# A mixture-of-experts tower on one core: block 0's chain first in the preamble, the table stored in parts

## Chip, cores, metric

One Trainium2 chip, one core. The metric is device time in microseconds (us) of one launch; three runs of the kernel before gave 931.81 to 932.52, median 932.52.

## What is computed

8192 token ids (32 sequences of 256) pick rows of a 1250 x 128 table `pe`. Then one attention and one expert layer, each on a layer norm, each added to its input. Cut to what matters:

```python
h = pe[x]                                           # 32, 256, 128
h = h + attn(layernorm(h), W, b)                    # q, k, v; decayed causal attention in chunks of 2
n = layernorm(h)
probs = softmax(n @ Wg); top_p, _ = top_k(probs, 2) # 8 experts
top_p = top_p / sum(top_p)
for i in range(2):                                  # every expert, scaled by the i-th gate
    w_in = n * top_p[..., i:i+1]
    g = gelu(einsum('btd,edf->ebtf', w_in, W1) + b1)
    out = out + einsum('ebtf,efd->btd', g, W2) + sum(b2)
h = h + out
```

Everything is float32.

## The kernel before

The tokens are cut into 16 blocks of 512. Per block a "front" (gather of rows, attention, layer norm, gates) feeds a "body" of 32 chunks (8 experts x 4 pieces of 128 hidden units). Chunk c: PE computes z in three passes with w1 and x split in high and low parts (`hidden`, helper `passes`, L760 to L762) into one of four PSUM banks; DVE multiplies z by both gates (`scale`, L650); ACT applies gelu (L461); POOL adds the two halves (`add`, L369); PE multiplies by w2 and accumulates (`mix`, L855, LAG = 8 chunks behind). Every fourth chunk is split in high and low parts too (`s_low` on DVE, through `low`, L562). The front of block b + 1 is woven into the body of block b at chunk numbers written by hand (`PE_AT`, `DVE_AT`, `ACT_AT`, `POOL_AT`); every engine runs its list in that order, and semaphores are the only link between engines.

Layer norm, q, k and v depend on the id alone. So a preamble computes them once per id: for ten tiles of 125 ids (`tab_p`, `tab_tiles`) DVE normalises (`tab_normalise`), PE transposes (`tab_turn`) and multiplies (`tab_rows`, L887), ACT copies the first four tiles out (`tab_rows` on ACT, L503), on which POOL adds the bias (`add_bias`, L374), and DVE adds and copies the other six (`tab_late`, L689). Each tile has 512 columns: the embedding, q, k, v (`COLS_H`, then three of 128). SP stores it to DRAM (`table_d`), two tiles and two row parts (112 and 13 rows) at a time. From block 1 on POOL gathers each token's row from there (`gather`, L345, four per block, 128 rows each); it waits for all stores before the first one. Block 0 does not use the table: its rows come from `pe`, and its q, k, v are computed in the preamble.

In the preamble also: w1 and w2 are loaded by SP once block 0's rows are there, w1 is split (`w1_high` on ACT, L429; `w1_low` on DVE, L562, eight pieces each), and block 0's front runs to its gates: `att_seq`, `att_norm`, `attend`, `residual`, `statistics`, `moments`, `rstd_of` and `shift_of` on POOL, `normalise`, `x_turn`, `x_high`, `logit`, `top_two`, `exps` on POOL, `gates`. The first gates reach all partitions through PE (`spread_first_gates`, L833) and two ACT copies; later ones go through DRAM.

What sets the order around the change, on PE in the body of block 0:

```python
for c in range(CHUNKS):
    if c == 0:
        te.wait_ge(x_lo_ok, b + 1)
    hidden(b, par, c)
    ...
    if first(b) and c == 1:
        spread_first_gates()
    ...
    if front_left and c == PE_AT["q"] + first(b):    # 1 + 1
        q_turn(a, nxt)      # waits for the four gathers of block 1
    if front_left and c == PE_AT["k"] + first(b):    # 2 + 1
        k_turn(a, nxt)
```

SP's queue in the preamble: ids of block 0, the table's embeddings into SBUF, constants and small weights, then (after block 0's rows) w1, w2, the other ids (7680 of 4 bytes), the stores.

Of the kernel before, what the change touches and what calls it, by code (L numbers as in the profile page):

```python
# [79 lines left out]
WARM_UPS = 12  # L80
TAB_STORE = 2
TAB_PARTS = (slice(0, 112), slice(112, 125))

# [25 lines left out]
def build(nc, tok, pe, w_qkv, b_qkv, w_gate, w1, b1, w2, b2, between_d, within_d, ident_d, out, table_d, gate_d):  # L109
# [9 lines left out]
    with ctx:  # L119
# [5 lines left out]
        def sem(name):  # L125
            return ctx.enter_context(nc.semaphore(name))
# [76 lines left out]
        def both_slots(c):  # L203
# [24 lines left out]
        w1_hi_ok, w1_lo_ok = sem("w1_hi_ok"), sem("w1_lo_ok")  # L228
        warmed = sem("warmed")
        cols_psum, cols_ok, b2_ok, b2_twice_ok, pool_consts = (  # L230
            sem(n) for n in ("cols_psum", "cols_ok", "b2_ok", "b2_twice_ok", "pool_consts"))
# [47 lines left out]
        def _(sp):  # L279
# [15 lines left out]
            for half in TAB_HALVES:  # L295
                for part in TAB_PARTS:
# [13 lines left out]
                         w1.rearrange("e d f -> d e f")).then_inc(w1_in, 16)  # L310
            sp.dma_start(w2_sb[:], w2.rearrange("e (c f) d -> f (e c) d", f=P)).then_inc(w2_in, 16)
            sp.dma_start(ids[:, TILES:], tok_v[:, TILES:]).then_inc(ids_in, 16)
            for j in range(0, tab_tiles, TAB_STORE):
                if j < TAB_EARLY:
                    sp.wait_ge(tab_ok, j // TAB_STORE + 1)
                else:
                    sp.wait_ge(tab_late_ok, j - TAB_EARLY + TAB_STORE)
                for part in TAB_PARTS:
                    sp.dma_start(table_v[part, j:j + TAB_STORE, :], tab[part, j:j + TAB_STORE, :]
                                 ).then_inc(tab_stored, 16)  # L320
# [12 lines left out]
        def _(pool):  # L333
# [27 lines left out]
            def exps(a):  # L361
                pool.wait_ge(top_ok, a * TILES + TILES)
                pool.tensor_tensor(top_rel[:], top[:, :, 1], top[:, :, 0], ALU.subtract).then_inc(top_rel_ok, 1)
                pool.wait_ge(top_rel_ok, a + 1)
                pool.tensor_tensor(top_exp[:, 1], euler[:], top_rel[:], ALU.pow).then_inc(top_exp_ok, 1)
# [5 lines left out]
            def add_bias(j):  # L371
                pair = tab[:, j:j + TAB_STORE, D:]
                pool.wait_ge(tab_raw, j + TAB_STORE)
                pool.tensor_tensor(pair, pair, b_all[0:tab_p, :].rearrange("p (o d) -> p o d", o=1).broadcast_to(  # L374
                    [tab_p, TAB_STORE, 3 * D]), ALU.add).then_inc(tab_ok, 1)
# [18 lines left out]
            add_bias(0)  # L394
            add_bias(2)
            rstd_of(moments_ok, var_eps_ok, rstd_ok, 0)
            shift_of(0)
            exps(0)
            pool.wait_ge(ids_in, 16)
            take_ids(1)  # L400
            await_ids(1)
            pool.wait_ge(tab_stored, 16 * len(TAB_PARTS) * (tab_tiles // TAB_STORE))
            for t in range(TILES):
# [21 lines left out]
        def _(act):  # L425
            b1_col = cols[:, ROW_B1:ROW_B2]

            def round_off(dst, src, done):
                act.activation(dst, src, ACT.Copy).then_inc(done, 1)  # L429
# [5 lines left out]
            def normalise(a, par):  # L435
                act.wait_ge(shift_ok, a + 1)
                for t in range(TILES):
                    act.activation(xn[:, t, :], h_mid[:, par, t, :], ACT.Identity, bias=minus_shift[:, t:t + 1],  # L438
                                   scale=rstd[:, t:t + 1]).then_inc(normed, 1)

            def x_high(a, par):
                act.wait_ge(xT_psum, a + 1)
                round_off(x_hi[:, par, :], even[:], x_hi_ok)
                act.activation(xT[:], even[:], ACT.Copy).then_inc(xT_ok, 1)

# [54 lines left out]
            def tab_rows(tiles):  # L500
                for j in tiles:
                    act.wait_ge(tab_psum, j + 1)
                    act.activation(tab[:, j, D:], tab_bank(j)[0:tab_p, 0:3 * D], ACT.Copy).then_inc(tab_raw, 1)  # L503

            w1_high(range(0, 4))
            tab_rows(range(0, 4))
            w1_high(range(4, EXPERTS))
            tab_rows(range(4, TAB_EARLY))
            normalise(0, 0)
# [34 lines left out]
        def _(dve):  # L544
# [91 lines left out]
            def scale(b, par, c):  # L636
                if c == 0:
                    if first(b):
                        dve.wait_ge(first_gates_ok, TOPK)
                    else:  # L640
                        dve.wait_ge(gate_in, b * 16)
                dve.wait_ge(z_ok, b * CHUNKS + (c + 1))
                if not (first(b) and c < PART_SLOTS):
                    dve.wait_ge(s_ok, b * CHUNKS + (c - PART_SLOTS + 1))
                if first(b) and c == SUM_SLOTS - TAB_SLOTS:
                    dve.wait_ge(tab_stored, 16 * len(TAB_PARTS) * (tab_tiles // TAB_STORE))
                if not (first(b) and c < SUM_SLOTS):
                    dve.wait_ge(mixed, b * CHUNKS + (c - SUM_SLOTS + 1))
                both = z[c % ZBUFS][:].rearrange("p (o n) -> p o n", o=1).broadcast_to([P, TOPK, BLK])
                dve.tensor_tensor(both_slots(c), both, gate_all[:, par], ALU.mult).then_inc(zs_ok, 1)  # L650
# [50 lines left out]
            att_norm(0)  # L701
            w1_low(range(0, 4))
            residual(0, 0)
            statistics(0, 0)
            await_statistics(0)
            moments(moments_ok)
            tab_late(range(TAB_EARLY, TAB_EARLY + 2))
            tab_late(range(TAB_EARLY + 2, tab_tiles))
            w1_low(range(4, 6))
            low(x_lo[:, 0], even[:], x_hi[:, 0], xT_ok, 1, x_lo_ok)  # L710
            w1_low(range(6, EXPERTS))
            await_logits(0)
            top_two(0)
            low(w2_lo[:], w2_sb[:, SPLIT_CHUNKS.start:SPLIT_CHUNKS.stop:SPLIT_CHUNKS.step, :], w2_hi[:], w2_hi_ok, 1, w2_lo_ok)
            gates(0)

# [40 lines left out]
        def _(te):  # L757
# [49 lines left out]
            def x_turn(a):  # L807
                if not first(a, 2):
                    te.wait_ge(o_ok, a - 1)
                te.wait_ge(normed, a * TILES + TILES)  # L810
                turn(even, lambda t: xn[:, t, :], xT_psum)
# [80 lines left out]
            turn(even, lambda t: xn[:, t, :], row_xT_psum)  # L892
            keep_warm(8)

# [9 lines left out]
            score(0, 1)  # L904
            tab_turn(1)
            tab_turn(2)
            te.wait_ge(v_ok, 1)
            tab_rows(range(0, 4))
            attend(0, 0)
            tab_rows(range(4, tab_tiles))  # L910
            x_turn(0)
            logit(0)
            te.wait_ge(w1_lo_ok, EXPERTS)

            def body(b, par, rows_left=True, front_left=True):
                a, nxt = b + 1, 1 - par
                for c in range(CHUNKS):
                    if c == 0:
                        te.wait_ge(x_lo_ok, b + 1)
                    hidden(b, par, c)  # L920
                    if c >= LAG:
# [3 lines left out]
                    elif not first(b):  # L925
                        mix(b - 1, nxt, CHUNKS + c - LAG)
                    if first(b) and c == 1:
                        spread_first_gates()
# [48 lines left out]
```

## Time and profile before

| | us |
|---|---|
| median of 3 runs | 932.52 (931.81 to 932.52) |
| the profiled execution | 931.66 |
| its span in the profile | 929.8 |
| PE, DVE busy | 897.7, 882.5 |
| POOL, ACT busy | 794.8, 709.6 |
| first scale of block 0 (DVE, L650) | at 47.32 |

Times below are from the span's start. A busy engine is one with an instruction in flight; for PE, whose matmuls overlap and whose ends are modelled, busy is not the same as at its peak. The granted clock (PEclk) is 1.00 at TensorE's 2.4 GHz level and 0.50 at the 1.2 GHz level. A line can be a helper's (L562 serves w1_low, x_lo, w2_lo and s_low; L767 every transposition of four tiles), so the tile names tell them apart; `w_raw` and `w_hi` stand for w1's tiles, and `w_raw` also for what later lives in w1_raw's room: the spread gates, yT and o.

### The profile page before, as it was taken

To read this page: it belongs to the slowest core of one execution; us is meant where nothing else is said; L and a number is where in the kernel's file an instruction comes from. 1 tells how busy PE (TensorE), PEld (TensorE's weight loads), DVE (VectorE), ACT (ScalarE), POOL (GpSimd) and SP (SyncE) were. 2 spreads that over 40 slices of the span, in tenths; PEclk is the share of its full clock that TensorE was granted. 3 is DMA by queue.
4 is the path that set the end of the run, shared out by engine and by line. 5 is a ranking of instruction groups with operands and counts; after the bars stand their busy time and mean duration, and the time that the engine had idled before them with its cause. 6 is when DMAs were issued, how large, how long until landed. Compare 5 with 4: busy or idle time off the path is not lost.

```text
span 929.8 us, 12936 instructions
## 1 busy us (share of the span) xinstructions
PE 897.7 (97%) x3502; PEld 606.4 (65%) x3502; DVE 882.5 (95%) x1261; ACT 709.6 (76%) x820; POOL 794.8 (85%) x703
## 2 busy tenths in 40 slices
PE   6688999999999999999999999999999999999998
PEld 5465666666666676666666666666766666666664
DVE  5789999999999999999999999999999999999995
ACT  2366868788786877878687887869788786888885
POOL 3477989989898998989899898989989898888985
PEclk9788999999999999999999999999999999999999
DMA  7720110201101010110101011010101101000000
GB/s 231 147 66 12 29 51 24 57 2 45 35 25 56 23 56 0 46 34 23 57 23 39 18 36 43 24 56 23 34 23 35 45 23 56 23 1 12 23 12 12
DMA packets 29140, 36.79 MB, mean 40 GB/s; under 512 B 10349, under 2 KB 20593, under 8 KB 29090
## 3 DMA queue, kind: packets, MB, share of 16 engines
q1 hardware_dynamic: 24162, 20.30, 7.6%
q0 software_dynamic: 4928, 15.99, 6.2%
q14 instruction: 39, 0.32, 0.1%
q8 instruction: 11, 0.18, 0.1%
HBM read 29.47 MB, written 6.82 MB: 39 GB/s over the span
## 4 chain that ended last, share of the span: by engine, by line
PE 51%; POOL 18%; DVE 16%; issue 12%; DMA 1%; DVEq 1%; POOLq 0%; ACT 0%
PE acc L855 20%; POOL ring L369 15%; DVE ring L650 8%; PE z L760 7%; PE z L762 7%; PE z L761 7%; DVE s_lo L562 2%; PE acc L762 2%; PE acc L761 2%; PE acc L760 2%; POOL rows L345 1%; PE even L767 1%; DVE stats L547 1%; DVE w_lo L562 1%; POOL rstd L353 1%
## 5 line engine op out<-in xcount | busy, mean ns | idle before, releaser
L369 POOL TENSOR_TENSOR ring<-ring 128x512 f32<-128x512 f32 x512 | 673.6, 1336 | 64.0 <-ACT ring L461 60.2
L461 ACT ACTIVATE ring<-ring,cols 128x1024 f32<-128x1024 f32 x512 | 576.3, 1146 | 175.3 <-DVE ring L650 172.7
L650 DVE TENSOR_TENSOR ring<-z,w_raw 128x1024 f32<-128x1024 f32 x512 | 601.6, 1211 | 16.7 <-PE z L762 7.9
L855 PE MATMUL acc<-ring,w_sb 128*128 128x512 f32 x768 | 393.2, 594 | 0.0
L760 PE MATMUL z<-x_hi,w_hi 128*128 128x512 f32 x512 | 314.3, 614 | 8.1 <-DVE ring L650 7.1
L762 PE MATMUL z<-x_hi,w_lo 128*128 128x512 f32 x512 | 204.0, 399 | 0.0
L761 PE MATMUL z<-x_lo,w_hi 128*128 128x512 f32 x512 | 203.4, 397 | 0.0
L562 DVE TENSOR_TENSOR s_lo<-ring,s_hi 128x512 fp32r<-128x512 f32 x128 | 168.8, 1319 | 0.6 <-ACT s_hi L429 0.5
L855 PEld LDWEIGHTS acc<-ring,w_sb 128*128 128x128 f32 x768 | 145.4, 189 | 35.7 <-issue 1.7
L760 PEld LDWEIGHTS z<-x_hi,w_hi 128*128 128x128 f32 x512 | 98.1, 192 | 86.3 <-issue 55.0
L761 PEld LDWEIGHTS z<-x_lo,w_hi 128*128 128x128 f32 x512 | 98.3, 192 | 62.9 <-issue 56.3
L762 PEld LDWEIGHTS z<-x_hi,w_lo 128*128 128x128 f32 x512 | 97.2, 190 | 22.9
L429 ACT ACTIVATE s_hi<-ring 128x512 fp32r<-128x512 f32 x128 | 78.8, 616 | 2.1 <-PE acc L762 2.0
L345 POOL DMA_INDIRECT rows<-row_q_k_v_by_id,ids_now x60 | 62.4, 1040 | 10.0 <-issue 7.5
L760 PE MATMUL acc<-s_hi,w_hi 128*128 128x512 f32 x128 | 51.1, 399 | 1.9 <-DVE s_lo L562 1.9
L762 PE MATMUL acc<-s_hi,w_lo 128*128 128x512 f32 x128 | 51.1, 399 | 0.0
L761 PE MATMUL acc<-s_lo,w_hi 128*128 128x512 f32 x128 | 50.9, 398 | 0.0
L438 ACT ACTIVATE xn<-h_mid,minus_shift,rstd 128x128 f32<-128x128 f32 x64 | 26.2, 480 | 5.5 <-POOL minus_shift L359 5.5
L760 PEld LDWEIGHTS acc<-s_hi,w_hi 128*128 128x128 f32 x128 | 24.0, 188 | 8.4 <-DVE s_lo L562 2.3
L761 PEld LDWEIGHTS acc<-s_lo,w_hi 128*128 128x128 f32 x128 | 24.1, 188 | 6.2 <-issue 0.5
L762 PEld LDWEIGHTS acc<-s_hi,w_lo 128*128 128x128 f32 x128 | 24.0, 187 | 5.4
L351 POOL TENSOR_TENSOR var_eps<-mean_var,eps 128x4 f32<-128x4 f32 x17 | 3.4, 202 | 25.5 <-DVE mean_var L558 25.5
(112 smaller groups left out, 556.1 us busy)
## 6 DMA issues: line engine op xcount, KB each, us to landing
w_raw<-gate_by_token SPq DMA_DIRECT2D x15, 512.0 KB, 3.7
out_h<-w_raw SPq DMA_DIRECT2D x16, 256.0 KB, 2.6
row_q_k_v_by_id<-ring SPq DMA_DIRECT2D x5, 448.0 KB
w_raw<-in_L_ffn_W SPq DMA_DIRECT2D x1, 2048.0 KB, 8.4
rows<-row_q_k_v_by_id,ids_now POOLq DMA_INDIRECT x60, 3.4
ring<-in_L_tok_pe SPq DMA_DIRECT2D x2, 280.0 KB
row_q_k_v_by_id<-ring SPq DMA_DIRECT2D x5, 52.0 KB
gate_by_token<-gate_rows SPq DMA_DIRECT2D x15, 4.0 KB
```

The lines of the kernel that those rows point to most:

```text
L345: pool.indirect_dma_start(out=dst, out_offset=None, in_=table, in_offset=bass.IndirectOffsetOnAxis(ap=ids_now[:, t:t + 1], axis=0)).then_i ...
L353: pool.tensor_tensor(rstd[:], var_eps[:], minus_half[:, 0:TILES], ALU.pow).then_inc(rstd_ok, 1)
L369: pool.tensor_tensor(sum_slot(c), sum_slot(c), part_slot(c), ALU.add).then_inc(s_ok, 1)
L429: act.activation(dst, src, ACT.Copy).then_inc(done, 1)
L438: act.activation(xn[:, t, :], h_mid[:, par, t, :], ACT.Identity, bias=minus_shift[:, t:t + 1], scale=rstd[:, t:t + 1]).then_inc(normed, 1)
L461: act.activation(both_slots(c), both_slots(c), ACT.Gelu, bias=b1_col[:, c:c + 1]).then_inc(g_ok, 1)
L562: dve.tensor_tensor(dst, full, hi.bitcast(F32), ALU.subtract).then_inc(done, 1)
L650: dve.tensor_tensor(both_slots(c), both, gate_all[:, par], ALU.mult).then_inc(zs_ok, 1)
L760: te.matmul(psum, w_hi, m_hi, start=start, stop=False)
L761: te.matmul(psum, w_hi, m_lo, start=False, stop=False)
L762: return te.matmul(psum, w_lo, m_hi, start=False, stop=stop)
L855: mm = te.matmul(acc[par][:], w2_sb[:, c, :], sum_slot(c), **ends)
```

## The change

- Table: its embeddings go from `pe` to `table_d` in one DRAM-to-DRAM copy, on SP behind w2 and ahead of the other ids. The stores carry only q, k and v (1536 bytes a row in place of 2048), in the order of tiles 0, 4, 6, 2, 8. `tab_stored` is awaited for 11 transfers in place of 10.
- Preamble on PE: keep_warm(8) goes, tab_turn(1) and (2) take its place; attend stands before the fourth table tile; x_turn also waits for `row_half_normed`; the wait for all of w1_lo becomes one per expert inside block 0's body. spread_first_gates moves from c == 1 to c == 3.
- On DVE: one w1_low ahead of h_mid in place of four, the others later; DVE normalises two of block 0's four tiles itself after waiting for POOL's rstd; it forms top_rel in POOL's place; the gates come before the last two w1_low and w2_lo.
- On ACT: table tiles 0, 1, then one w1_high, tiles 2, 3, then seven; two tiles of normalise; xT ahead of x_hi.
- On POOL: add_bias(2) after block 0's shift; exps(0) only takes the power.

The diff, with little around it:

```diff
--- before.py
+++ after.py
@@ -79,6 +79,8 @@
 TAB_STORE = 2
+TAB_STORE_ORDER = (0, 4, 6, 2, 8)
+TAB_STORES = 1 + len(TAB_STORE_ORDER) * 2
@@ -227,6 +229,7 @@
         warmed = sem("warmed")
+        row_half_normed = sem("row_half_normed")
@@ -309,14 +312,15 @@
             sp.dma_start(w2_sb[:], w2.rearrange("e (c f) d -> f (e c) d", f=P)).then_inc(w2_in, 16)
+            sp.dma_start(table_d[:, COLS_H], pe).then_inc(tab_stored, 16)
             sp.dma_start(ids[:, TILES:], tok_v[:, TILES:]).then_inc(ids_in, 16)
-            for j in range(0, tab_tiles, TAB_STORE):
+            for j in TAB_STORE_ORDER:
                 for part in TAB_PARTS:
-                    sp.dma_start(table_v[part, j:j + TAB_STORE, :], tab[part, j:j + TAB_STORE, :]
+                    sp.dma_start(table_v[part, j:j + TAB_STORE, D:], tab[part, j:j + TAB_STORE, D:]
@@ -359,8 +363,9 @@
             def exps(a):
-                pool.wait_ge(top_ok, a * TILES + TILES)
-                pool.tensor_tensor(top_rel[:], top[:, :, 1], top[:, :, 0], ALU.subtract).then_inc(top_rel_ok, 1)
+                if not first(a):
+                    pool.wait_ge(top_ok, a * TILES + TILES)
+                    pool.tensor_tensor(top_rel[:], top[:, :, 1], top[:, :, 0], ALU.subtract).then_inc(top_rel_ok, 1)
@@ -392,14 +397,14 @@
             add_bias(0)
-            add_bias(2)
             shift_of(0)
+            add_bias(2)
             await_ids(1)
-            pool.wait_ge(tab_stored, 16 * len(TAB_PARTS) * (tab_tiles // TAB_STORE))
+            pool.wait_ge(tab_stored, 16 * TAB_STORES)
@@ -434,14 +439,18 @@
                 act.wait_ge(shift_ok, a + 1)
-                for t in range(TILES):
+                for t in range(TILES // 2 if first(a) else TILES):
                 act.wait_ge(xT_psum, a + 1)
-                round_off(x_hi[:, par, :], even[:], x_hi_ok)
-                act.activation(xT[:], even[:], ACT.Copy).then_inc(xT_ok, 1)
+                if first(a):
+                    act.activation(xT[:], even[:], ACT.Copy).then_inc(xT_ok, 1)
+                    round_off(x_hi[:, par, :], even[:], x_hi_ok)
+                else:
+                    round_off(x_hi[:, par, :], even[:], x_hi_ok)
+                    act.activation(xT[:], even[:], ACT.Copy).then_inc(xT_ok, 1)
@@ -502,10 +511,10 @@
 
-            w1_high(range(0, 4))
-            tab_rows(range(0, 4))
-            w1_high(range(4, EXPERTS))
-            tab_rows(range(4, TAB_EARLY))
+            tab_rows(range(0, 2))
+            w1_high(range(0, 1))
+            tab_rows(range(2, TAB_EARLY))
+            w1_high(range(1, EXPERTS))
@@ -643,7 +652,7 @@
                 if first(b) and c == SUM_SLOTS - TAB_SLOTS:
-                    dve.wait_ge(tab_stored, 16 * len(TAB_PARTS) * (tab_tiles // TAB_STORE))
+                    dve.wait_ge(tab_stored, 16 * TAB_STORES)
@@ -699,20 +708,28 @@
             att_norm(0)
-            w1_low(range(0, 4))
+            w1_low(range(0, 1))
             tab_late(range(TAB_EARLY, TAB_EARLY + 2))
+            dve.wait_ge(rstd_ok, 1)
+            for t in range(TILES // 2, TILES):
+                dve.tensor_scalar(xn[:, t, :], h_mid[:, 0, t, :], mean_var[:, t, 0:1], rstd[:, t:t + 1],
+                                  ALU.subtract, ALU.mult).then_inc(row_half_normed, 1)
             tab_late(range(TAB_EARLY + 2, tab_tiles))
-            w1_low(range(4, 6))
-            low(x_lo[:, 0], even[:], x_hi[:, 0], xT_ok, 1, x_lo_ok)
-            w1_low(range(6, EXPERTS))
+            w1_low(range(1, 3))
+            low(x_lo[:, 0], even[:], x_hi[:, 0], x_hi_ok, 1, x_lo_ok)
+            w1_low(range(3, 4))
             top_two(0)
+            dve.wait_ge(top_ok, TILES)
+            dve.tensor_tensor(top_rel[:], top[:, :, 1], top[:, :, 0], ALU.subtract).then_inc(top_rel_ok, 1)
+            w1_low(range(4, 6))
+            gates(0)
+            w1_low(range(6, EXPERTS))
             low(w2_lo[:], w2_sb[:, SPLIT_CHUNKS.start:SPLIT_CHUNKS.stop:SPLIT_CHUNKS.step, :], w2_hi[:], w2_hi_ok, 1, w2_lo_ok)
-            gates(0)
@@ -807,7 +824,7 @@
                     te.wait_ge(o_ok, a - 1)
-                te.wait_ge(normed, a * TILES + TILES)
+                te.wait_ge(normed, a * TILES + TILES // 2)
@@ -890,7 +907,8 @@
             turn(even, lambda t: xn[:, t, :], row_xT_psum)
-            keep_warm(8)
+            tab_turn(1)
+            tab_turn(2)
@@ -902,21 +920,21 @@
             score(0, 1)
-            tab_turn(1)
-            tab_turn(2)
             te.wait_ge(v_ok, 1)
-            tab_rows(range(0, 4))
+            tab_rows(range(0, TAB_BANKS))
             attend(0, 0)
-            tab_rows(range(4, tab_tiles))
+            tab_rows(range(TAB_BANKS, tab_tiles))
+            te.wait_ge(row_half_normed, TILES // 2)
             logit(0)
-            te.wait_ge(w1_lo_ok, EXPERTS)
                         te.wait_ge(x_lo_ok, b + 1)
+                    if first(b) and c % (CHUNKS // EXPERTS) == 0:
+                        te.wait_ge(w1_lo_ok, c * EXPERTS // CHUNKS + 1)
@@ -924,7 +942,7 @@
                         mix(b - 1, nxt, CHUNKS + c - LAG)
-                    if first(b) and c == 1:
+                    if first(b) and c == ZBUFS - 1:
                         if front_left:
```

## Rows read from the trace of the kernel before

**Rows 1.** Page of the whole run, part 1: engine busy us (share of the span) xinstructions.

```profile
span 929.8 us, 12936 instructions
...
PE 897.7 (97%) x3502; PEld 606.4 (65%) x3502; DVE 882.5 (95%) x1261; ACT 709.6 (76%) x820; POOL 794.8 (85%) x703
```

**Rows 2.** Chain of waits that ended last, 0 to 90 us: start us, us, what.

```profile
39.97 0.31 DVE top L605 x4
40.35 1.10 POOL top_rel L363
...
42.97 1.06 POOL rows L345
...
46.85 3.79 DMA rows<-row_q_k_v_by_id,ids_now
50.69 1.11 PE even L767 x4
```

**Rows 3.** DVE in order of time: start us, us, operation [idle before <-releaser].

```profile
24.28 5.74 DVE L562 TENSOR_TENSOR w_lo<-w_raw,w_hi 128x512 fp32r<-128x512 f32 x4
...
36.89 1.28 DVE L562 TENSOR_TENSOR w_lo<-w_raw,w_hi 128x512 fp32r<-128x512 f32 x2
...
43.00 0.16 DVE L620 TENSOR_TENSOR gate<-top_exp,odd 128x8 f32<-128x8 f32 x1
47.32 3.49 DVE L650 TENSOR_TENSOR ring<-z,w_raw 128x1024 f32<-128x1024 f32 x3 [4.16 <-ACT w_raw L433]
53.12 1.23 DVE L650 TENSOR_TENSOR ring<-z,w_raw 128x1024 f32<-128x1024 f32 x1 [2.31 <-PE z L762]
...
56.40 1.53 DVE L562 TENSOR_TENSOR s_lo<-ring,s_hi 128x512 fp32r<-128x512 f32 x1
57.85 1.21 DVE L650 TENSOR_TENSOR ring<-z,w_raw 128x1024 f32<-128x1024 f32 x1
58.99 0.54 DVE L573 TENSOR_TENSOR att<-even,between 128x384 f32<-128x384 f32 x1
```

**Rows 4.** Stretches: us, length, busy PE, PEld, DVE, ACT, POOL, PEclk, share, GB/s.

```profile
18.00:25.00 7.00, 5.62 (x31) 3.98 (x30) 5.92 (x21) 3.92 (x10) 0.00 (x0) 1.00 1.06 288
25.00:29.00 4.00, 4.00 (x20) 2.58 (x19) 4.00 (x3) 3.03 (x7) 3.78 (x2) 1.00 1.47 18
29.00:40.00 11.00, 5.35 (x18) 3.32 (x18) 8.94 (x23) 3.68 (x7) 2.06 (x5) 0.81 0.75 233
...
50.00:56.00 6.00, 5.31 (x17) 4.43 (x18) 2.78 (x3) 4.63 (x6) 4.66 (x5) 0.50 0.00 1
```

**Rows 5.** DMA issues up to 60 us: tile, queue, KB each, median us to landing.

```profile
ids<-in_x SPq DMA_DIRECT2D x1, 30.0 KB, 19.6
...
w_sb<-in_L_ffn_W SPq DMA_DIRECT2D x1, 0.5 KB, 15.4
```

**Rows 6.** SP's queue in order of time, same columns as rows 3.

```profile
11.87 10.32 SPq L312 DMA_DIRECT2D ids<-in_x  x1
27.27 10.48 SPq L319 DMA_DIRECT2D row_q_k_v_by_id<-ring  x10
```

**Rows 7.** PE in order of time, same columns as rows 3.

```profile
14.78 1.95 PE L861 MATMUL acc<-ident 128*128 128x128 f32 x16
...
43.22 3.44 PE L833 MATMUL acc<-ident,gate 128*128 128x128 f32 x16 [0.26 <-DVE gate L620]
...
51.45 0.78 PE L760 MATMUL z<-x_hi,w_hi 128*128 128x512 f32 x1
...
52.88 1.05 PE L767 MATMUL odd<-ident,rows 128*128 128x128 f32 x4
```

**Rows 8.** ACT in order of time, same columns as rows 3.

```profile
33.80 1.65 ACT L438 ACTIVATE xn<-h_mid,minus_shift,rstd 128x128 f32<-128x128 f32 x4 [5.47 <-POOL minus_shift L359]
```

**Rows 9.** Tile s_lo, whole run: duration ns min/median/max.

```profile
L562 DVE TENSOR_TENSOR s_lo<-ring,s_hi x128: 680/1262/3593, 56.4 to 919.2; 128x512 fp32r<-128x512 f32 x128
```

**Rows 10.** POOL in order of time, same columns as rows 3.

```profile
69.92 4.99 POOL L369 TENSOR_TENSOR ring<-ring 128x512 f32<-128x512 f32 x4
```

## The prediction

> **What bounds the kernel now.** The page first: PE is busy 97% and DVE 95% of 929.8 us [rows 1]. Once block 0 has its gates the kernel is a full pipe, so nothing in the change is worth more than what it does to the start of that pipe. The chain of waits is read next, for the first 60 us: it says through whom the pipe starts. Top two values at 39.97, their difference and power on POOL from 40.35, then POOL's four gathers of block 1's rows from 42.97, the last landing at 50.64, and PE's q_turn (L767) on them at 50.69 [rows 2]. DVE's list shows the start itself: gate at 43.00, first scale (L650) at 47.32 after waiting for ACT's copies of the spread gates, three scales, then 2.31 us of waiting for PE, which stood in q_turn [rows 3]. From 57.85 DVE runs without a gap, to the first att_seq of block 1 at 58.99 and on [rows 3]. So 58.99 is my mark: scale 5 is done there, and a shift of this mark goes to the end, as no engine behind it has slack to take it back [rows 1].
>
> **The change, part by part.**
>
> *Preamble order.* On PE the eight filler matmuls of keep_warm(8) (two passes each; 1.95 us with the ends modelled, 1.79 on the chain) give way to six table transposes of about 0.8 us, so q, k, v and the attention of block 0 come 1.0 us earlier [rows 7]. On DVE four w1_low in a row (24.28, 5.74 us) become one, before h_mid: four took 1.43 us each while POOL added biases beside them; one alone costs 0.6 (two in 1.28 at 36.89), so h_mid, statistics and moments come about 5 us earlier with the 1.0 [rows 3]. The last POOL step before normalise ends at 33.80 now [rows 8]; it would end near 28.6, but ACT is still in w1_high(1..7) until about 29.4, an estimate (seven pieces of some 0.55 behind tab_rows(3), which waits for PE behind attend). Two tiles there cost half of 1.65 us [rows 8], the other two run on DVE meanwhile. DVE's new wait for rstd_ok has tab_late(6..9) and three w1_low queued behind it, and PE's tab_rows(9) and the stores wait for those; it lasts about 0.5 us. The rest (xT before x_hi, top_rel on DVE in 0.2 us where POOL took 0.3) adds or saves a few tenths. In sum: gate at about 36 instead of 43.00, seven us earlier. The per-expert waits for w1_lo and the move of w2_lo cost nothing: DVE is through with them at about 38, long before the pipe starts (below). If that cover went, each w1_low would cost 0.6.
>
> *Where these seven us go.* spread_first_gates moves from c == 1 to c == 3 on PE. q_turn for block 1 stands at c == 2 (PE_AT["q"] + 1) and PE works its list in order: now the spread gates, and with them ACT's copies and DVE's first scale, stand **behind** q_turn and the gathers. Before, only the fourth scale stood behind them. So the start of the pipe is set by the moment at which the gathers land, and the early gates wait on PE.
>
> *When the gathers land.* POOL has its power at about 35 and then waits for tab_stored. The stores' order on SP's queue sets that. The stretches: w2's 2 MB move until 25.0 at 288 GB/s; ids, 7680 elements of 4 bytes, hold the engines until 29.0 at 18 GB/s; only then the stores move, 2.56 MB at 233 GB/s with pauses until 40 [rows 4]. ids was issued at 11.87 and landed 19.6 us later, at 31.5 [rows 5, 6], and the first store, issued at 27.27 [rows 6], moved nothing before 29. The new copy goes in ahead of ids, so ids and every store move behind it, whatever the order in which the parts become ready. Terms:
> - w2 done, 25.0: unchanged, nothing ahead of it on SP changes.
> - Copy, 640 KB in 512-byte rows. No DRAM-to-DRAM copy is in the trace. From below, w2's rate (512-byte rows too, but one end in SBUF): 2.2 us. From above, twice the time at the stores' 233 GB/s, as DRAM is at both ends: 5.5. I take the middle, 3.9.
> - ids: 4.0.
> - Stores, now 1.92 MB: 6.7 us at 288 GB/s, up to 8.2 at 233. I take 6.7: all are issued when ids is through, without the pauses.
> - From last byte to semaphore: up to 2.5 (ids: 31.5 against 29.0), perhaps nothing; I take 1.4 (w2 was issued at about 11.0 and landed 15.4 later [rows 5], against 25.0).
>
> Sum: 41.0, bounds 37.9 and 45.2. Gathers from first start to landing: 50.64 - 42.97 = 7.7 [rows 2], and 0.3 to begin: landed at **49.0** (45.9 to 53.2).
>
> The page "DMA: Bandwidth & Descriptors" of the Trainium skill (section on why a DMA increments its semaphore by 16) says that a copy is split over the largest number up to 16 that divides its slowest dimension, here 10 of 1250 rows. By it and w2's rate per engine the copy would take an estimated 3.5 us on ten of the sixteen, and the sum would end 0.4 us earlier; no row of this trace shows such a copy.
>
> *From there to my mark.* q_turn to the next hidden: 51.45 - 50.69 = 0.76 [rows 2, 7]. Hidden(3) takes 52.88 - 51.45 = 1.43 [rows 7]. Spread to first scale: 47.32 - 43.22 = 4.10 [rows 3, 7]. Together 6.3 us, all at the granted clock of 0.50, the 1.2 GHz level, which PE showed for six us after its pause before q_turn [rows 4]; after a pause from about 36 to 49 it will again. First scale at **55.3** (52.2 to 59.5), eight us later than now. But four z banks are then full, so DVE runs without the 2.31 and its like: six scales at 1.13 and the first s_low with 1.45 (57.85 - 56.40) are 8.3 us [rows 3]. Mark at 63.6 (60.5 to 67.8) against 58.99: **4.6 us later** (1.5 to 8.8).
>
> *After the mark* I take nothing back. One thing is loose: an s_low took 3.59 us, the longest of 128, median 1.26 [rows 9]; it stood through four POOL adds in a row from 69.92 [rows 10]. POOL's thirteen adds of 1.25 [rows 10] and four gathers of 1.06 with 0.3 between [rows 2] up to there are about 22 us of work, and DVE with its banks full needs about as much, so I expect such a run again; gone, it would give 2.3.
>
> **Sum.** The profiled execution took 931.66 with a span of 929.8; plus 4.6 is 936.3. The median of the runs lies 0.9 above the profiled one, which gives 937.1; I say 937.0.
>
> **The rivals.**
> 1. *The mechanism above*, slower: for it, PE's order in the code and the six us of slow clock [rows 4]. Against it: the price hangs on the copy. With the copy at 5.5 and stores at 8.2 it is +8.8, 941.3. Chance 0.65 for slower by over 0.2%.
> 2. *Faster.* The gathers land at the lower end (45.9), and PE takes the 6.3 us at full clock, so some 2.6 less; mark 1.1 us earlier than now. With the long s_low gone as well, 3.4 less than now: 929.1. It decides from a landing before about 44.4 at the slow clock, or 47 at the full one. For it: DVE's three us of stalls between the first scales do go. Against it: the sum of four transfers on the same sixteen engines leaves little room. Chance 0.2.
> 3. *The DMA part does not do what it says*: the parts become ready early, but nothing leaves before ids is through, while the copy only moves bytes from the stores to a place ahead of them. Then table and gathers come as before, first scale at about 57, the banks full: mark later by 6, 938.5. It lies within rival 1's range and its chance.
> 4. *No change*: gathers land at about 45 to 46.5 and the full banks pay for it: 932.5. Chance 0.15.
>
> **How the numbers follow.** 0.2% of this kernel is 1.9 us, about what a measurement of it can tell from no change. Slower 0.65, same 0.15, faster 0.2. The range runs from 930.0 (leaving out the better half of rival 2, 0.1) to 941.5 (leaving out a copy that takes more than its upper bound, 0.1).
>
> **What would show it.** Right: gate on DVE near 36; PE idle from about 37 until q_turn; spread (L833's line) after q_turn and not before; first scale some 6 us behind the landing of the gathers; four or five scales then without a wait; copy and ids one after the other from 25 us on. Wrong: gathers landing before 45, or spread ahead of q_turn, or DVE idle between the first scales. If the gathers land at 49 and the end is still no later, the time was taken back within block 0, and the s_low rows and the granted clock up to 110 us would say where.

## The result, and the profile after

The changed kernel takes 939.67 us (939.12 to 940.26) where the kernel before took 932.52: a ratio of 1.0077 [1.006, 1.0095], slower, 7.2 us by the medians. The profiled executions differ by 940.23 - 931.66 = 8.6 us. The time lies in the range and on the side forecast. The way there was half another one: the start of the pipe moved nearly as forecast, but that costs half a microsecond at the end, and the other eight come from a thing that the prediction does not name.

The page of the changed kernel, part 1 (columns as in rows 1):

```profile
span 938.4 us, 12913 instructions
...
PE 896.0 (95%) x3486; PEld 603.5 (64%) x3486; DVE 878.1 (94%) x1264; ACT 709.0 (76%) x818; POOL 794.1 (85%) x702
```

Against [rows 1]: the span is 8.6 us longer, and PE, DVE and POOL are each busy a little less. No engine got more work; somebody waits. DVE carries out three operations more (1264 for 1261): two `normalise` and `top_rel`. That number matters later.

**The start.** Stretches of the changed kernel: us, length, busy PE, PEld, DVE, ACT, POOL (x instructions), PEclk, DMA share, GB/s.

```profile
12.00:19.00 7.00, 5.80 (x21) 3.30 (x21) 4.02 (x19) 2.15 (x5) 1.22 (x2) 0.76 0.98 333
19.00:25.00 6.00, 4.87 (x24) 3.21 (x22) 4.87 (x18) 2.56 (x6) 1.06 (x1) 1.00 1.06 291
25.00:28.00 3.00, 2.52 (x16) 2.12 (x17) 2.15 (x5) 0.24 (x1) 0.75 (x1) 1.00 0.94 227
28.00:32.00 4.00, 3.42 (x11) 1.57 (x10) 3.46 (x15) 4.00 (x9) 2.63 (x5) 1.00 1.10 25
32.00:40.00 8.00, 5.96 (x23) 3.75 (x22) 7.31 (x20) 2.68 (x5) 2.37 (x3) 0.79 0.81 242
48.00:53.00 5.00, 4.65 (x19) 4.36 (x20) 0.00 (x0) 0.51 (x1) 0.00 (x0) 0.50 0.00 0
...
62.40:69.40 7.00, 7.00 (x22) 5.31 (x21) 6.69 (x21) 4.09 (x5) 6.67 (x6) 0.69 0.27 75
76.40:83.40 7.00, 7.00 (x26) 4.53 (x25) 6.97 (x15) 5.12 (x8) 6.68 (x9) 1.00 0.01 5
```

From 25 us the transfers follow one another: the copy to 28 (about 3.0 us, at 227 GB/s), ids to 32 (4.0 us, 25 GB/s), the stores to about 39.4 (the 242 GB/s of that row hold an idle end). The 48 to 53 row shows PE at a granted clock of 0.50, the 1.2 GHz level, while it carries `q_turn` and the spread of the gates. The chain of waits, from the last store to the first scale (start us, us, what):

```profile
37.07 3.03 DMA row_q_k_v_by_id<-ring
...
40.87 1.06 POOL rows L349
...
44.74 3.56 DMA rows<-row_q_k_v_by_id,ids_now
48.35 1.11 PE even L784 x4
...
50.75 2.98 PE acc L850 x16
53.74 0.61 ACT w_raw L438
54.38 1.24 DVE ring L659
```

The last store is known at 40.10, the gathers land at 48.30, `q_turn` goes first, the spread of the gates (L850) second, and the first scale (L659) starts at 54.38. DVE's list, in the columns of [rows 3]:

```profile
38.31 0.16 DVE L629 TENSOR_TENSOR gate<-top_exp,odd 128x8 f32<-128x8 f32 x1
...
54.38 5.75 DVE L659 TENSOR_TENSOR ring<-z,w_raw 128x1024 f32<-128x1024 f32 x5 [13.56 <-ACT w_raw L438]
60.04 1.38 DVE L571 TENSOR_TENSOR s_lo<-ring,s_hi 128x512 fp32r<-128x512 f32 x1
61.35 1.21 DVE L659 TENSOR_TENSOR ring<-z,w_raw 128x1024 f32<-128x1024 f32 x1
62.48 0.54 DVE L582 TENSOR_TENSOR att<-even,between 128x384 f32<-128x384 f32 x1
...
76.56 0.68 DVE L571 TENSOR_TENSOR s_lo<-ring,s_hi 128x512 fp32r<-128x512 f32 x1
...
77.16 0.86 DVE L556 BATCH_NORM_STATS2 stats<-h_mid 128x6 f32<-128x128 f32 x4
...
88.04 0.69 DVE L571 TENSOR_TENSOR x_lo<-even,x_hi 128x512 fp32r<-128x512 f32 x1 [0.18 <-ACT xT L453]
...
91.75 1.22 DVE L659 TENSOR_TENSOR ring<-z,w_raw 128x1024 f32<-128x1024 f32 x1 [0.79 <-PE odd L835]
92.89 0.38 DVE L614 MAX8 top<-odd 128x8 f32<-128x8 f32 x4
...
267.38 3.47 DVE L659 TENSOR_TENSOR ring<-z,w_raw 128x1024 f32<-128x1024 f32 x3
272.95 1.23 DVE L659 TENSOR_TENSOR ring<-z,w_raw 128x1024 f32<-128x1024 f32 x1 [2.10 <-POOL ring L374]
```

The gates were ready at 38.31 (43.00 before, [rows 3]), and DVE, through with the preamble, waited 13.56 us for the first scale. From there five scales run without a wait. My mark, the first `att_seq` of block 1, is at 62.48 against 58.99 [rows 3]: 3.49 us later. The next rows follow this lag to the gates of block 1, and the last two belong to block 4, in the middle of the run, where a scale stands behind 2.10 us of idle time. The same places in the list of the kernel before:

```profile
71.87 3.59 DVE L562 TENSOR_TENSOR s_lo<-ring,s_hi 128x512 fp32r<-128x512 f32 x1
...
75.39 0.86 DVE L547 BATCH_NORM_STATS2 stats<-h_mid 128x6 f32<-128x128 f32 x4
...
87.02 0.69 DVE L562 TENSOR_TENSOR x_lo<-even,x_hi 128x512 fp32r<-128x512 f32 x1 [0.95 <-ACT xT L444]
...
91.21 1.23 DVE L650 TENSOR_TENSOR ring<-z,w_raw 128x1024 f32<-128x1024 f32 x1 [1.27 <-PE odd L818]
92.35 0.38 DVE L605 MAX8 top<-odd 128x8 f32<-128x8 f32 x4
...
266.73 4.60 DVE L650 TENSOR_TENSOR ring<-z,w_raw 128x1024 f32<-128x1024 f32 x4
271.26 1.04 DVE L562 TENSOR_TENSOR s_lo<-ring,s_hi 128x512 fp32r<-128x512 f32 x1
272.44 4.62 DVE L650 TENSOR_TENSOR ring<-z,w_raw 128x1024 f32<-128x1024 f32 x4
```

Read pair by pair, the lag of 3.49 is 77.16 - 75.39 = 1.77 at the statistics and 92.89 - 92.35 = 0.54 at the top values. The `s_low` ahead of the statistics took 3.59 us before and 0.68 after, 2.91 less; ahead of `x_lo` and of the scale before the top values DVE waited 0.95 and 1.27 us before, 0.18 and 0.79 after, 1.25 less. Against these, 1.2 us more were lost right behind the mark.

The time of an `s_low` hangs on POOL. Of the 128 in the kernel before, 6 took under 0.75 us, and each of the other 122 ended 0.55 to 0.56 us after the end of a POOL add; in the changed kernel it is 10 and 118. So an `s_low` that starts beside an add of POOL is done only behind it. The long one started at 71.87, and POOL's adds of [rows 10] ran without a gap to 74.91. In the changed kernel it started at 76.56, just ahead of an add at 76.60, and this time it was the add that took longer, 1.78 us in place of 1.28. Of the 1.2 us lost behind the mark, 0.81 are another such meeting: the `s_low` at 70.03 took 1.49 us, the same one at 66.15 before 0.68.

Two stretches of the kernel before bear on the two waits (columns as above):

```profile
72.90:79.90 7.00, 4.04 (x12) 2.29 (x11) 6.97 (x12) 2.35 (x3) 3.88 (x7) 0.78 0.00 0
79.90:86.90 7.00, 7.00 (x22) 4.28 (x21) 6.17 (x6) 6.37 (x12) 5.86 (x5) 0.73 0.01 2
```

While DVE stood in the long `s_low`, PE ran short of work (4.04 us busy of 7) and its granted clock fell below 1.00, to 0.78 and 0.73. In the changed kernel the clock was at 0.69 right behind the mark, in the stretch in which the 1.2 us were lost, and at 1.00 from 76 on (the last two rows of the stretches above). From 72 to 80 us it averaged 0.79 to 0.84 in all six kernels of this document that have an `s_low` of 3.58 to 3.60 us, and 1.00 in the eight that have none. That the clock made the two waits behind it is read from this coincidence alone. The 0.81 us are not the clock's: with it at 1.00 behind the mark (the change with 12 and with 40 memsets, below) that `s_low` took 1.88 and 1.86. In block 4 the scales of the kernel before run on without a break.

**Where the 8.6 us are.** SP issues the store of each block's output (`out_h`). The first issue and the distances from one to the next show where a block is longer:

| block | before | after |
|---|---|---|
| 0 (issued at) | 127.33 | 127.87 |
| 1, 2 | 54.70, 54.64 | 54.75, 54.69 |
| 3, 4 | 54.97, 54.69 | 56.57, 54.66 |
| 5, 6 | 54.73, 54.67 | 56.28, 54.69 |
| 7, 8 | 55.13, 54.71 | 56.64, 54.66 |
| 9, 10 | 54.71, 54.68 | 56.28, 54.67 |
| 11, 12 | 54.83, 54.66 | 56.53, 54.69 |
| 13, 14, 15 | 53.16, 49.53, 39.99 | 53.16, 49.56, 39.98 |

Two things stand there. By the end of block 0 only 0.54 of the 3.49 us is left. And five spacings, every second one, are 1.5 to 1.7 us longer, 7.93 in sum; 0.54 + 7.93 is nearly the whole difference. Every second block is one turn of the hardware loop over blocks 2 to 13, which holds two blocks: six turns, five returns to its head. The waits of DVE in the changed kernel (us in total, times, longest) show the same five:

```profile
DVE ring L659 <- POOL ring L374: 9.9, 5, 2.2
```

The row blames POOL. But of POOL's four adds ahead of 272.95 (267.06 to 272.39), the one that this scale waits for, four chunks back, ended at about 269.7 (the four took 5.33 us), while DVE's previous scale ended at 270.85. The semaphore had been there for over a microsecond when DVE stopped.

### The profile page after: what moved, and what is told of

Same layout as the page of the kernel before. It is cut to its first block, busy times and chain, and to the rows that moved or that the text cites. A ratio compares the mean times of both kernels' runs of the same rounds, so it can differ in the third digit from the quotient of the medians.

```text
span 938.4 us, 12913 instructions
## 1 busy us (share of the span) xinstructions
PE 896.0 (95%) x3486; PEld 603.5 (64%) x3486; DVE 878.1 (94%) x1264; ACT 709.0 (76%) x818; POOL 794.1 (85%) x702
## 4 chain that ended last, share of the span: by engine, by line
PE 51%; DVE 18%; POOL 15%; issue 13%; DMA 1%; ACT 1%; DVEq 1%; SPq 0%; POOLq 0%
PE acc L872 19%; POOL ring L374 12%; DVE ring L659 9%; PE z L777 7%; PE z L778 7%; PE z L779 7%; DVE s_lo L571 2%; PE acc L779 2%; PE acc L778 2%; PE acc L777 2%; PE even L784 1%; DVE stats L556 1%; POOL rows L349 1%; DVE h_mid L606 1%; PE odd L835 1%
## 5 line engine op out<-in xcount | busy, mean ns | idle before, releaser
L659 DVE TENSOR_TENSOR ring<-z,w_raw 128x1024 f32<-128x1024 f32 x512 | 601.9, 1211 | 30.5 <-ACT w_raw L438 13.6
L571 DVE TENSOR_TENSOR s_lo<-ring,s_hi 128x512 fp32r<-128x512 f32 x128 | 166.5, 1300 | 0.6 <-ACT s_hi L434 0.4
```

The lines of the kernel that those rows point to most:

```text
L571: dve.tensor_tensor(dst, full, hi.bitcast(F32), ALU.subtract).then_inc(done, 1)
```

## Experiments

Two theories of the five stalls. **P**: it is the place of DVE's loop in DVE's stream of instructions; the three instructions put ahead of the loop moved it. **D**: it is the order or the timing of the work that the change brought about, such as POOL adding later or a bank coming free later. P says that three small instructions, put into the kernel *before* in a pause of DVE, bring the stalls; D says that they change nothing. Ratios below are to the kernel before, timed beside each.

**The old kernel with three small memsets on DVE ahead of the loop.**

```diff
+            for n in range(3):
+                dve.memset(pad[:, n:n + 1], 0.0)
             run_blocks((dve, body))
```

> The kernel before, with three memsets of one column on DVE ahead of block 0's body, in DVE's pause before the first scale (43 to 47 us): no work for anyone else, but DVE's loop stands three instructions later in its stream, as in the kernel after. Theory P (place): the 8 us lost after block 1 come from where DVE's loop stands, as a stall of about 2.1 us of DVE at each of the five returns of the loop; expects these stalls here, 1.6 us in each of five blocks, about 940.5. Theory D (data): they come from the changed order of work; expects 932.5 and no stall at the loop's returns.

938.22 us, ratio 1.0073 [1.0044, 1.0101]. DVE's waits in it:

```profile
DVE ring L651 <- POOL ring L370: 9.6, 6, 1.9
```

The five returns (and a sixth wait) are there; the spacings at the returns are 56.28, 56.37, 56.24, 56.35 and 56.33. P stands, D falls: the order of work in this kernel is the old one. The memsets write a new tile that nothing reads; the stalls do not need it, as the change has none and stalls.

**The change, with three instructions fewer.** Six of the eight `w1_low` are merged into three of 1024 columns, so DVE has as many instructions ahead of its loop as before, with the same work; PE's waits are adapted.

```diff
-            w1_low(range(1, 3))
+            w1_low_pair(1)       # one tensor_tensor over both experts
...
-            w1_low(range(4, 6))
+            w1_low_pair(4)
...
-            w1_low(range(6, EXPERTS))
+            w1_low_pair(6)
```

> The kernel after, with three pairs of w1_low on DVE as one instruction of 1024 columns each in place of two of 512: the same work, three instructions fewer ahead of the loop, so DVE's loop stands where it stands in the kernel before. Theory P: no stall at the loop's returns, 8 us less than after, 931.5 to 932. Theory D: 939.7 as after. Either way the mark (first att_seq of block 1 on DVE) stays near 62.5.

931.88 us, ratio 1.0005 [0.9992, 1.0018]. DVE's list:

```profile
54.09 5.75 DVE L659 TENSOR_TENSOR ring<-z,w_raw 128x1024 f32<-128x1024 f32 x5 [13.26 <-ACT w_raw L438]
...
62.19 0.54 DVE L582 TENSOR_TENSOR att<-even,between 128x384 f32<-128x384 f32 x1
```

The start is that of the change (mark 62.19), the stalls are gone (54.86, 55.09, 55.01, 54.80, 54.81 at the returns), and first `out_h` is at 127.44. So with the loop at its old place the change is worth nothing either way, and the eight us belong to the place of the loop.

**How far does the stalling place reach?** The page "Runtime: NRT & Kernel Launch" of the Trainium skill (section "Instruction fetch mechanics") says that an engine holds two blocks of 256 instructions, and that a taken branch to a block no longer held stalls for its fetch. Read on DVE's loop of 328 instructions, that would give stalls over a long stretch of places, an estimated 70 instructions of it, worked out from that page. So the loop was moved, by one instruction in the old kernel and by 12 to 76 memsets in the changed one, which is 15 to 79 beyond the old place.

```diff
+            for n in range(76):      # 12, 40, 56, 64 in others; 1 in the kernel before
+                dve.memset(pad[:, n:n + 1], 0.0)
             run_blocks((dve, body))
```

> The kernel after with 64 one-column memsets on DVE ahead of block 0's body, in DVE's pause between 41 and 54 us. DVE's loop has 328 instructions. If it is only the three instructions more than before that decide (a fixed limit that the loop's end has crossed), the stalls at the loop's returns stay. If the loop stalls whenever its first and last instruction lie in pieces of the stream that are too far apart, 64 more are a test of where the next piece begins. The Trainium skill's page 'Runtime: NRT & Kernel Launch' (section on instruction fetch mechanics) says that instructions are fetched in blocks of 256 and two are held, and that a taken branch to a block no longer held stalls: with the boundary just crossed by the loop's end, the loop's start would reach its own next boundary after about 70 more. By that, 64 more still stall: about 940, returns of about 2.1 us.

> The same with 76 memsets. By a fixed limit that the loop's end has crossed: stalls as in after, 940. By the rule of blocks of 256 from the page 'Runtime: NRT & Kernel Launch' of the Trainium skill: the start has passed its boundary, the loop lies in two blocks again, no stalls: about 932. The work is the same in both and hidden in DVE's pause.

> The kernel before with one memset on DVE ahead of the body. Tells where between 0 and 3 more instructions the stalls at the loop's returns begin. If at the first: five blocks of 56.3 in place of 54.8 and about 938; if not: 931 to 932.

> The kernel after with 40 memsets on DVE ahead of the body; DVE's loop then stands 43 instructions later than in before. At 1 and 3 more it stalled at its returns, at 67 and 79 not. If the places where it stalls are one stretch whose length is the loop's 328 instructions less one block of 256, that is 72, or somewhat less: 43 still stalls, about 939, blocks of 56.3 behind each return. If the stretch is short (a few places just behind a boundary): no stalls, about 931.

> The same with 56 memsets, 59 instructions later than in before. One stretch of 72 places or a little less: still stalls, about 939, unless the stretch ends before 59; a short stretch: none, about 931.

> The kernel after with 12 memsets on DVE ahead of the body: DVE's loop 15 instructions later than in before. It stalled at its returns at 1 and 3 more, not at 43 and beyond. If the stretch is only a few places wide: no stalls, about 931. If it is some tens wide: stalls, about 939.

| loop's place, from the old one | kernel | us | spacing at the returns |
|---|---|---|---|
| 0 | before | 932.52 | 54.71 to 55.13 |
| 0 | the change, merged | 931.88 | 54.80 to 55.09 |
| +1 | old, 1 memset | 938.20 | 56.13 to 56.18 |
| +3 | the change | 939.67 | 56.28 to 56.64 |
| +3 | old, 3 memsets | 938.22 | 56.24 to 56.37 |
| +15 | change, 12 | 929.55 | 54.74 to 54.78 |
| +43 | change, 40 | 929.53 | 54.72 to 54.77 |
| +59 | change, 56 | 931.38 | 54.74 to 54.78 |
| +67 | change, 64 | 930.97 | 54.74 to 54.76 |
| +79 | change, 76 | 930.74, ratio 0.9983 [0.9971, 0.9995] | 54.76 to 54.77 |

The times of +1, +15, +43, +59 and +67 are single ones, so there the spacings are what counts. Of the places tried only +1 and +3 lose time. The long stretch beyond them is not there, and the measurement decides over that reading of the Trainium skill, which put the border at the loop's end. In the old kernel with one memset the stall sits one operation later than in the change, ahead of `s_low` and not ahead of the fourth scale (DVE's list):

```profile
267.32 4.71 DVE L651 TENSOR_TENSOR ring<-z,w_raw 128x1024 f32<-128x1024 f32 x4
272.84 1.48 DVE L563 TENSOR_TENSOR s_lo<-ring,s_hi 128x512 fp32r<-128x512 f32 x1 [0.82 <-issue]
```

Two instructions less ahead of the loop, one operation later: the stall stays at one place of the stream, not of the work. That fits a border in the stream just behind the loop's head, which is an inference. Places between +3 and +15 or below 0 were not tried.

The view of a single source line also holds DVE's branch and register instructions, which the lists above leave out (`DVEq`). The line of the loop at its first return, in the kernel before (L261) and in the change with 12 memsets (L265), with the start in us behind the durations:

```profile
L261 DVEq COMPARE_BRANCH  x1: 68/68/68, 266.8 to 266.8; - x1
L261 DVEq FUSED_REGOPS  x1: 63/63/63, 269.7 to 269.7; - x1
...
L265 DVEq COMPARE_BRANCH  x1: 68/68/68, 265.7 to 265.7; - x1
L265 DVEq FUSED_REGOPS  x1: 63/63/63, 266.1 to 266.1; - x1
```

From the branch to the first instruction at the loop's head it takes 2.8 to 3.1 us at places 0, +1, +3, +67 and +79, and 0.3 at +15, +43 and +59. Three scales that DVE still has in hand cover this. At 0, +1 and +3 a second pause follows, 1.9 to 2.3 us from one register instruction to the next, in all of them ahead of the 320th instruction of DVE that the trace records; at +67 and +79 no step among these instructions takes over 0.9. At +3 that instruction is the first scale of the new turn and at +1 its first `s_low`, so DVE stands. In the kernel before it comes behind both of them, and while they run (270.13 to 272.30) the pause costs nearly nothing. So the three instructions did not make the pause, they took its cover away. What DVE waits for in it no run shows.

**Early gates used.** The other term of the prediction is that seven us of earlier gates buy nothing because the spread stands behind `q_turn`. Here the spread goes back to c == 1, with and without the merge.

```diff
-                    if first(b) and c == ZBUFS - 1:
+                    if first(b) and c == 1:
                         spread_first_gates()
```

> The kernel after, with spread_first_gates back at c == 1, ahead of q_turn: one part undone. First scale expected near 43 in place of 54.4; then DVE waits for the fourth z behind q_turn (48.4), mark near 56.5 in place of 62.5, and before 58.99. If a shift of the mark goes to the end (as the prediction said): 6 us less than after, 933.7. If block 0 gives such shifts back through its long s_low and PE's slow stretch, as between before and after: 937 to 939.7. By theory P the stalls at the loop's returns stay.

> Both edits: spread_first_gates at c == 1 and the three merged pairs of w1_low. Theory P with shifts that go to the end: 926; with block 0 giving them back: 929 to 932. Theory D: as the kernel with the gates first alone.

DVE's list of the first of them, with the stalls still in:

```profile
40.87 3.48 DVE L659 TENSOR_TENSOR ring<-z,w_raw 128x1024 f32<-128x1024 f32 x3 [0.53 <-ACT w_raw L438]
50.70 1.22 DVE L659 TENSOR_TENSOR ring<-z,w_raw 128x1024 f32<-128x1024 f32 x1 [6.34 <-PE z L779]
...
56.58 0.54 DVE L582 TENSOR_TENSOR att<-even,between 128x384 f32<-128x384 f32 x1
...
69.47 3.59 DVE L571 TENSOR_TENSOR s_lo<-ring,s_hi 128x512 fp32r<-128x512 f32 x1
```

The first scale is at 40.87; after three, DVE waits 6.34 us for a fourth z behind `q_turn`, and the mark is at 56.58, 5.9 us ahead of the change. The 3.59 us `s_low` is back, and of the 5.9 block 0 leaves 4.26 (first `out_h` at 123.61). Times: 935.71, ratio 1.0065 [1.0036, 1.0094], between the two times expected; with the merge 928.11, ratio 0.9971 [0.9956, 0.9986], faster than the kernel before.

**And `q_turn` one chunk later**, on top of both, on PE and ACT, so that a fourth z is there before PE waits for the gathers.

```diff
-                    if front_left and c == PE_AT["q"] + first(b):
+                    if front_left and c == PE_AT["q"] + 2 * first(b):
...          # "k", and ACT_AT, the same
```

> The version with the gates first and the merged pairs (928.1), with q_turn and k_turn of block 1 one chunk later in block 0 on PE (c == 3 and 4) and their copies on ACT one later too. The fourth z no longer stands behind the gathers: DVE scales four chunks from 41.3 to 45.9 and waits for the fifth, at about 50.5; mark near 55.5 in place of 56.7. If shifts pass on: 927; if block 0's long s_low takes them: 928.

```profile
41.35 4.62 DVE L659 TENSOR_TENSOR ring<-z,w_raw 128x1024 f32<-128x1024 f32 x4 [0.50 <-ACT w_raw L438]
50.74 1.23 DVE L659 TENSOR_TENSOR ring<-z,w_raw 128x1024 f32<-128x1024 f32 x1 [4.77 <-PE z L785]
...
54.06 0.54 DVE L582 TENSOR_TENSOR att<-even,between 128x384 f32<-128x384 f32 x1
...
66.95 3.60 DVE L571 TENSOR_TENSOR s_lo<-ring,s_hi 128x512 fp32r<-128x512 f32 x1
```

Four scales run from 41.35, the wait is 4.77, the mark is at 54.06, the first `out_h` at 120.97. 925.71 us (925.37 to 925.91), ratio 0.995 [0.9934, 0.9967]: the best of all, and below the 927 to 928 expected; the mark too came earlier, by 1.4 us, than the 55.5 expected.

**No copy.** The change with the merge, the DRAM-to-DRAM copy taken out and whole rows stored again.

```diff
-            sp.dma_start(table_d[:, COLS_H], pe).then_inc(tab_stored, 16)
...
-                    sp.dma_start(table_v[part, j:j + TAB_STORE, D:], tab[part, j:j + TAB_STORE, D:]
+                    sp.dma_start(table_v[part, j:j + TAB_STORE, :], tab[part, j:j + TAB_STORE, :]
```

> The merged kernel (no stalls at the loop's returns) without the DRAM-to-DRAM copy: the stores carry whole rows of 2048 bytes, 2.56 MB in place of 1.92, in the new order. Theory: copy and stores share the same engines behind w2 and ids, so the copy only moves bytes to an earlier place; the gathers land within 1.5 us of where they land with it (48.3), first scale within 1.5 us of 54.1, time 931.9 give or take 1. Rival: the copy takes bytes off the end of the queue, so without it the table is stored some 2 us later and the first scale comes at 56 or later.

The stores' stretch (columns as above) and the first scale:

```profile
29.00:38.00 9.00, 7.46 (x26) 5.03 (x27) 7.17 (x18) 4.99 (x10) 5.12 (x6) 0.81 0.88 282
```

```profile
53.53 5.75 DVE L658 TENSOR_TENSOR ring<-z,w_raw 128x1024 f32<-128x1024 f32 x5 [12.96 <-ACT w_raw L437]
```

ids now moves from 25 on and the stores from 29 to a little under 38; this stretch averages 282 GB/s, that of the shorter rows 242. The first scale is at 53.53 against 54.09 with the copy, and the time is 931.73, ratio 0.9996 [0.9982, 1.001]. The copy saves nothing; it costs half a microsecond of a start that is worth nothing at the end.

## Why the prediction was right and where it was wrong

- **Gate at about 36**: 38.31. The step "q, k, v and the attention of block 0 come 1.0 us earlier" failed: the first `att_seq` of block 0 came at 21.37 on DVE, 20.31 before. PE's granted clock averaged 0.76 from 12 to 19 us, in the stretch in which `keep_warm(8)` used to run, and 1.00 in the kernel before. In the five padded forms of the change it was 1.00 there, that `att_seq` came at 19.47 to 19.86 and the gate at 36.4 to 36.8; why they kept the upper level no run shows. The two us cost nothing, since the spread waits for the gathers anyway.
- **w2 done at 25.0, copy 3.9, ids 4.0, stores 6.7, receipt 1.4, sum 41.0**: 25 again, then about 3.0, 4.0, 7.4 and 0.7, sum 40.1. The copy was sized too long and the stores too short: 1.92 MB in 7.4 us are 260 GB/s and not 288. Without the copy, 2.56 MB in rows of 2048 bytes took about 8.4 us, some 300; whether the longer rows or the missing copy make this difference no run separates. The estimate of 3.5 for the copy by the Trainium skill ("DMA: Bandwidth & Descriptors") lies between mine and the measured; on how many engines it ran no row shows.
- **Landing at 49.0, then 6.3 us at the slow clock, first scale at 55.3**: 48.30, 6.08 and 54.38. Each within 1 us, with PE's granted clock at 0.50 as expected. Then five scales without a wait, as forecast. That the early gates lie idle behind `q_turn` is shown by the runs with the spread at c == 1: 13.5 us earlier first scale, 5.9 us earlier mark.
- **Mark 4.6 later**: 3.49; the missing 1.1 is the transfers (0.9 less) and what stands behind the landing (0.2 and 0.2 less), against gathers that took 8.2 in place of 8.0.
- **The step that failed**: "After the mark I take nothing back", and with it "a shift of this mark goes to the end, as no engine behind it has slack to take it back" and "I expect such a run again". Block 0 took back 2.95 of 3.49 us, by the rows above -2.91 (the `s_low`), -1.25 (two waits) and +1.2. I had the row of the long `s_low` and a price of 2.3 for it, and took it to come again, so that its weight in the sum was nothing; what follows it, PE's waits and the lower clock, I did not price. In the kernels whose DVE starts early and then waits for PE (before, its two padded forms, the three with the spread at c == 1) an `s_low` of 3.58 to 3.60 is there; in those whose DVE starts late on four full banks (the change, with merge or pads, and without the copy) it is not. It meets POOL's run of adds at another point, by the rows above: just ahead of an add, and not inside one. Why DVE's late start brings it there no run takes apart.
- **What was missing**: 7.93 us for the place of DVE's loop. No term of mine counted instructions ahead of a loop. Without it the change is rival 4, no change, as the merged form shows; I gave that 0.15, by another way than the one that came true. That the time fell near my 937.0 is luck: the forecast loss of 4.6, of which 0.54 stayed, was replaced by one that I had not seen.
- **Rival 3**, the copy only moves bytes, is what the run without it shows, but not its first scale at about 57: it came at 54.38, and between the merged forms the copy costs about 0.5 of it.

## What to carry to other kernels

A change of a few instructions ahead of a hardware loop can cost more than what it was made for: look at the spacing of the loop's turns before and after, and where every return has grown by the same amount, put in or merge a few instructions ahead of the loop before judging the change. Near the start of a pipe, give a long row that hangs on how two engines meet a chance to go, and price it. And where a result comes earlier, follow it through the queue of the engine that hands it on; here two lines (spread at c == 1, `q_turn` one chunk later) turned a worthless gain into 0.5%.

## What the hardware showed that was not expected

A return of DVE's loop at an unlucky place leaves about 2.1 us of idle time, of which some 1.6 reach the end; five returns cost 8 us of 932, and one or three instructions make the difference. The list of DVE's operations files it as a wait for POOL, whose semaphore had been set long before, or as "issue"; DVE's branch and register instructions show it as a pause, and the pause is there in the kernel before too, under operations that cover it. An `s_low` on DVE beside an add of POOL ended 0.55 to 0.56 us behind the add, 122 times of 122, so three adds in a row made 3.59 us of 0.68. And such a long operation of DVE went with PE's clock: with the 3.59 us `s_low` PE was busy 4.04 of 7 us, and its granted clock averaged 0.78 and 0.73 over the 14 us in which it happened and that followed; without it, 1.00.
